# The eps of ten layer normalisations moved into the aggregation of their statistics

## The edit

In the statistics of a normalisation, each group is a count, a mean and count times variance. The statistics tile gets a third group with count 0, mean 0 and count times variance of eps times the width, written once at the start on GpSimd (there is one tile for each of the two eps). `bn_aggr` then takes three groups, and the separate addition of eps is gone; `bn_aggr` has a second wait, for those constants. The power reads the variance out of the aggregate. In the first normalisation and the one after the experts one power works on both tiles, after the second aggregate. `tile0_first` is gone and `staggered` takes its place. In the router the counts times variance of the two groups and eps are summed into the third group, the two are set to zero, and then the aggregates run. In the normalisation at the end of the attention block the steps `ieps` and `oeps` drop out of the order.

```diff
 def norm_steps(before=(), ends=("apply",), order=abreast):
-    return [(f"{n}{t}", 1) for n, t in order((*before, "stats", "aggr", "eps"))] + [...]
+    return [(f"{n}{t}", 1) for n, t in order((*before, "stats", "aggr"))] + [...]
...
-        st = sb("st", [P, T, 6])
+        st = {eps: sb(f"st{n}", [P, T, 9]) for n, eps in enumerate((1e-5, 1e-12))}
         mv = sb("mv", [P, T, 2])
-        ve = sb("ve", [P, T])
...
-        mix_pool = Steps(sem("mix_pool"), ("rk", 1), ("rq", 1), ("rstd", T))
+        mix_pool = Steps(sem("mix_pool"), ("rk", 1), ("rq", 1), ("rstd", 1))
...
-        x2_pool = Steps(sem("x2_pool"), ("rstd", T), ("x2b", 1))
+        x2_pool = Steps(sem("x2_pool"), ("rstd", 1), ("x2b", 1))
...
-            "istats0 iaggr0 ieps0 igain0 istats1 iaggr1 iapply0 ieps1 ostats0 igain1 oaggr0 oeps0 "
-            "iapply1 ostats1 oaggr1 oeps1 oapply0 oapply1").split()]
+            "istats0 iaggr0 igain0 istats1 iaggr1 iapply0 ostats0 igain1 oaggr0 "
+            "iapply1 ostats1 oaggr1 oapply0 oapply1").split()]
...
-                nc.vector.bn_stats(st[:, t, :], src[t]).then_inc(steps.sem, 1)
+                nc.vector.bn_stats(st[eps][:, t, 0:6], src[t]).then_inc(steps.sem, 1)
 
             def aggr(t):
                 dve.wait_ge(steps.sem, steps.after(f"{tag}stats{t}"))
-                nc.vector.bn_aggr(mv[:, t, :], st[:, t, :]).then_inc(steps.sem, 1)
-
-            def with_eps(t):
-                dve.wait_ge(steps.sem, steps.after(f"{tag}aggr{t}"))
-                nc.vector.tensor_scalar(ve[:, t:t + 1], mv[:, t, 1:2], eps, None, ALU.add).then_inc(steps.sem, 1)
+                dve.wait_ge(set_pool.sem, set_pool.after("eps3"))
+                nc.vector.bn_aggr(mv[:, t, :], st[eps][:, t, :]).then_inc(steps.sem, 1)
...
         def norm_apply(dve, steps, src, dst, power, t, tag=""):
-            dve.wait_ge(power.sem, power.after(tag + "rstd", t))
+            dve.wait_ge(power.sem, power.after(tag + "rstd", min(t, power.count[tag + "rstd"] - 1)))
...
         def norm_power(pool, steps, vec, tag=""):
-            for t in range(T):
-                pool.wait_ge(vec.sem, vec.after(f"{tag}eps{t}"))
-                nc.gpsimd.tensor_tensor(rs[:, t:t + 1], ve[:, t:t + 1], minus_half[:, 0:1], ALU.pow).then_inc(steps.sem, 1)
+            n = T // steps.count[tag + "rstd"]
+            for t in range(0, T, n):
+                pool.wait_ge(vec.sem, vec.after(f"{tag}aggr{t + n - 1}"))
+                nc.gpsimd.tensor_tensor(rs[:, t:t + n], mv[:, t:t + n, 1], minus_half[:, 0:n], ALU.pow).then_inc(steps.sem, 1)
...
                 for t in range(T):
-                    nc.vector.bn_stats(rst[:, t, :], hidden[t]).then_inc(route_vec.sem, 1)
-                for t in range(T):
-                    after("stats", t)
+                    nc.vector.bn_stats(rst[:, t, 0:6], hidden[t]).then_inc(route_vec.sem, 1)
+                after("stats", T - 1)
+                dve.wait_ge(set_pool.sem, set_pool.after("eps4"))
+                nc.vector.scalar_tensor_tensor(out=rst[:, :, 8], in0=rst[:, :, 2], scalar=1e-6 * R, in1=rst[:, :, 5],
+                                               op0=ALU.add, op1=ALU.add).then_inc(route_vec.sem, 1)
+                after("spread")
+                nc.vector.tensor_scalar(rst[:, :, 2:6:3], rst[:, :, 2:6:3], 0.0, None, ALU.mult).then_inc(route_vec.sem, 1)
+                after("cleared")
+                for t in range(T):
                     nc.vector.bn_aggr(rmv[:, t, :], rst[:, t, :]).then_inc(route_vec.sem, 1)
-                after("aggr", T - 1)
-                nc.vector.tensor_scalar(rve[:], rmv[:, :, 1], 1e-6, None, ALU.add).then_inc(route_vec.sem, 1)
...
             def with_gain(t):
+                dve.wait_ge(m.sem, m.after(f"iaggr{t}"))
...
+            nc.gpsimd.memset(rstat[0][:, :, 6:8], 0.0).then_inc(set_pool.sem, 1)
+            for eps in (1e-5, 1e-12):
+                nc.gpsimd.memset(st[eps][:, :, 6:8], 0.0).then_inc(set_pool.sem, 1)
+                nc.gpsimd.memset(st[eps][:, :, 8:9], eps * D).then_inc(set_pool.sem, 1)
```

More of the change, by code:

```diff
@@ L83, in __init__ @@
     def __init__(self, sem, *steps):
-        self.sem, self.first, self.n = sem, {}, 0
+        self.sem, self.first, self.count, self.n = sem, {}, dict(steps), 0
         for name, count in steps:
@@ L106, in staggered @@
     return sorted(((n, t) for n in names for t in range(T)), key=lambda x: names.index(x[0]) + 1.5 * x[1])
[L109 to L113, removed]
 def norm_steps(before=(), ends=("apply",), order=abreast):
-    return [(f"{n}{t}", 1) for n, t in order((*before, "stats", "aggr", "eps"))] + [(f"{n}{t}", 1) for t in range(T) for n in ends]
+    return [(f"{n}{t}", 1) for n, t in order((*before, "stats", "aggr"))] + [(f"{n}{t}", 1) for t in range(T) for n in ends]
 def handed_pe(i):
@@ L193, in build @@
         hn = sb("hn", [P, T, R])
-        rstat = (sb("rst", [P, T, 6]), sb("rmv", [P, T, 2]), sb("rve", [P, T]), sb("rrs", [P, T]))
+        rstat = (sb("rst", [P, T, 9]), sb("rmv", [P, T, 2]), sb("rrs", [P, T]))
         hT = sb("hT", [R, N])
@@ L269, in build @@
         w3_scaled = sem("w3_scaled")
-        set_pool = Steps(sem("set_pool"), *[(name, 1) for name in ("mean_of", "half", "ones", "pads", "x2pad", "warm",
+        set_pool = Steps(sem("set_pool"), *[(name, 1) for name in ("mean_of", "half", "eps4", "eps0", "eps1", "eps2", "eps3", "ones", "pads", "x2pad", "warm",
                                                                    "offset", "centred")])
@@ L283, in build @@
         route_act = Steps(sem("route_act"), ("gelu", 1), ("lead", 1), ("wT", 1))
-        route_vec = Steps(sem("route_vec"), ("stats", T), ("aggr", T), ("eps", 1), ("norm", T), ("best", T), ("which", T),
+        route_vec = Steps(sem("route_vec"), ("stats", T), ("spread", 1), ("cleared", 1), ("aggr", T), ("norm", T), ("best", T), ("which", T),
                           ("less", 1), ("whichf", 1), ("first", T), ("apart", T), ("both", T), ("twice", T), ("weight", 1),
@@ L299, in build @@
         conv_vec = Steps(sem("conv_vec"), ("tap1", TAPS), ("q_bias", 1), ("tap2", len(VEC2)), ("both", 1), ("q_bias_sw", 1),
-                         *norm_steps(before=("sum",), ends=("apply", "kv"), order=tile0_first))
+                         *norm_steps(before=("sum",), ends=("apply", "kv"), order=staggered))
         conv_pool = Steps(sem("conv_pool"), ("tap1", TAPS - 1), ("tap2", len(pool2) - 1), ("rstd", T))
@@ L306, in build @@
         att_vec = [Steps(sem(f"att_vec{i}"), ("k0", 3), ("k1", 3), ("kmh", 1), ("q0", 2), ("qc1", 1), ("kvm", 1), ("qs1", 1),
-                         ("den", 1), ("z", 1), *norm_steps(before=("oz", "sum"), order=tile0_first,
+                         ("den", 1), ("z", 1), *norm_steps(before=("oz", "sum"), order=staggered,
                                                            ends=("apply", "kv") if i + 1 < L else ("apply",))) for i in range(L)]
@@ L333, in stats @@
                     ready(t)
-                nc.vector.bn_stats(st[:, t, :], src[t]).then_inc(steps.sem, 1)
+                nc.vector.bn_stats(st[eps][:, t, 0:6], src[t]).then_inc(steps.sem, 1)
             def aggr(t):
                 dve.wait_ge(steps.sem, steps.after(f"{tag}stats{t}"))
-                nc.vector.bn_aggr(mv[:, t, :], st[:, t, :]).then_inc(steps.sem, 1)
-            def with_eps(t):
-                dve.wait_ge(steps.sem, steps.after(f"{tag}aggr{t}"))
-                nc.vector.tensor_scalar(ve[:, t:t + 1], mv[:, t, 1:2], eps, None, ALU.add).then_inc(steps.sem, 1)
-            return {tag + "stats": stats, tag + "aggr": aggr, tag + "eps": with_eps}
+                dve.wait_ge(set_pool.sem, set_pool.after("eps3"))
+                nc.vector.bn_aggr(mv[:, t, :], st[eps][:, t, :]).then_inc(steps.sem, 1)
+            return {tag + "stats": stats, tag + "aggr": aggr}
         def norm_apply(dve, steps, src, dst, power, t, tag=""):
-            dve.wait_ge(power.sem, power.after(tag + "rstd", t))
+            dve.wait_ge(power.sem, power.after(tag + "rstd", min(t, power.count[tag + "rstd"] - 1)))
             nc.vector.tensor_scalar(dst[:, t, :], src[t], mv[:, t, 0:1], rs[:, t:t + 1], ALU.subtract, ALU.mult).then_inc(steps.sem, 1)
@@ L994, in _ @@
             number = router[:, ROUTER["number"]]
-            rst, rmv, rve, rrs = rstat
+            rst, rmv, rrs = rstat
             hidden = [route_bank[:, t * R:(t + 1) * R] for t in range(T)]
@@ L1178, in _ @@
             normalise(dve, m, sums, xhat, 1e-12, conv_pool, (conv_sum,), conv_summed, then=kv_scaled_by(0, m, conv_pe),
-                      order=tile0_first)
+                      order=staggered)
             cos_t, sin_t = (tokens(late[:, LATE[n]]) for n in ("cos_t", "sin_t"))
@@ L1331, in _ @@
                 if e == 2:
-                    pool.wait_ge(route_vec.sem, route_vec.after("eps"))
-                    nc.gpsimd.tensor_tensor(rstat[3][:], rstat[2][:], minus_half[:, 0:T], ALU.pow).then_inc(route_pool.sem, 1)
```

(2 more changed lines are left out.)

## The program it belongs to

```python
def _layernorm(x, axis=-1, eps=1e-05):
    m = jnp.mean(x, axis=axis, keepdims=True)
    v = jnp.var(x, axis=axis, keepdims=True)
    return (x - m) / jnp.sqrt(v + eps)
...
# in the router of _L0_ffn_ref
h = (h - mu) * jax.lax.rsqrt(var + LN_EPS) * ln_scale + ln_bias      # LN_EPS = 1e-06
...
# in _L1_attn_ref
def layernorm(x, g, b):
    ...
    return (x - m) / jnp.sqrt(v + EPS_LN) * g + b                    # EPS_LN = 1e-12
...
h = layernorm(h + x, ln0_g, ln0_b)            # after two convolutions
for i in range(Wq.shape[0]):                  # 4 linear-attention layers, each ends in a layernorm
    h = linear_attention(h, Wq[i], bq[i], Wk[i], bk[i], Wv[i], bv[i], lnA_g[i], lnA_b[i])
f = gelu(h @ W1 + b1) @ W2 + b2
return layernorm(f + h, ln2_g, ln2_b)
...
x = L0_attn_x                                 # (8, 256, 128)
x = _layernorm(x + _L0_attn_ref(x, ...))
x = _layernorm(x + _L0_ffn_ref(x, ...))       # 8 experts, top 2
x = _layernorm(x + _L1_attn_ref(x, ...))
x = _layernorm(x + _L1_ffn_ref(x, ...))       # ternary weights
```

## Baseline

| quantity | before |
|---|---|
| time, median of 3 runs (lowest to highest) | 129.41 us (129.23 to 129.95) |
| the profiled execution: its time | 129.3 us |
| the profiled execution: its span, slowest core (all cores) | 127.5 us (126.8 to 127.5) |
| TensorE products busy | 118.2 us, 93% |
| VectorE busy | 90.9 us, 71% |
| ScalarE busy | 75.5 us, 59% |
| GpSimd busy | 43.2 us, 34% |
| the chain that ended last, by engine | TensorE 72%, VectorE 13%, GpSimd 6%, issue 3%, DMA 3%, ScalarE 1% |
| granted TensorE clock, mean per core | 0.994 to 1.000 |

### Its profile

The page is one execution under the profiler, slowest core; times in us unless marked ns, Lnnn a source line. Parts: engine busy times, 40 slices in busy tenths (PEclk is TensorE's granted clock), DMA queues, the critical chain, the costliest instruction groups (busy, mean ns, idle before and its releaser), DMA issues.

```text
span 127.5 us, 2582 instructions; the slowest of 8 cores (126.8 to 127.5 us)
## 1 busy us (share of the span) xinstructions
PE 118.2 (93%) x892; PEld 109.2 (86%) x892; DVE 90.9 (71%) x313; ACT 75.5 (59%) x189; POOL 43.2 (34%) x65
## 2 busy tenths in 40 slices
PE   6977999999999999999997999999999996999980
PEld 6875999999999999988994978779797995999970
DVE  0088165434999989867849989899998986887032
ACT  4442776637556379658963868777592921873220
POOL 5035629935475200034635333150423051000011
PEclk9999999999999999999999999999999999999999
DMA  3799994742499995000000000000000000000001
GB/s 116 166 308 312 337 333 172 247 137 120 158 293 281 333 339 245 0 0 3 5 3 0 0 0 3 0 5 0 3 0 0 5 0 0 0 0 5 0 0 41
DMA packets 2463, 12.66 MB, mean 99 GB/s; under 512 B 273, under 2 KB 657, under 8 KB 2194
## 3 DMA queue, kind: packets, MB, share of 16 engines
q1 hardware_dynamic: 2450, 12.49, 30.8%
HBM read 12.36 MB, written 0.13 MB: 98 GB/s over the span
## 4 chain that ended last, share of the span: by engine, by line
PE 72%; DVE 13%; POOL 6%; issue 3%; DMA 3%; ACT 1%; POOLq 0%
PE bank L478 11%; PE bank L377 11%; PE bank L382 10%; PE bank L378 10%; POOL rs L365 4%; PE bank L606 4%; PE bank L637 3%; PE bank L613 3%; PE bank L371 3%; DVE st L334 3%; DMA first<-in_first 3%; DVE xhat L349 2%; PE bank L662 2%; PE bank L690 2%; PE bank L696 1%
## 5 line engine op out<-in xcount | busy, mean ns | idle before, releaser
L365 POOL TENSOR_TENSOR rs<-ve,minus_half 128x1 f32<-128x1 f32 x20 | 11.6, 583 | 56.6 <-DVE ve L342 56.4
L1108 DVE SCALAR_TENSOR_TENSOR p<-bank,router,g 128x256 f32<-128x256 f32 x32 | 15.4, 480 | 11.4 <-ACT g L819 10.1
L819 ACT ACTIVATE g<-bank,router 128x256 f32<-128x256 f32 x32 | 15.0, 473 | 13.3 <-PE bank L382 13.3
L377 PE MATMUL bank<-x1hi,w1hi 128*128 128x256 f32 x64 | 20.9, 326 | 0.4 <-ACT x1hi L771 0.4
L1325 POOL TENSOR_TENSOR w1lo<-expert,w1hi 128x512 fp32r<-128x512 f32 x14 | 17.6, 1278 | 9.9 <-ACT w1hi L765 9.8
L478 PE MATMUL bank<-expert,p 128*128 128x128 f32 x128 | 19.4, 276 | 0.0
L382 PE MATMUL bank<-x1lo,w1hi 128*128 128x256 f32 x64 | 18.2, 284 | 0.0
L378 PE MATMUL bank<-x1hi,w1lo 128*128 128x256 f32 x64 | 18.1, 283 | 0.0
L478 PEld LDWEIGHTS bank<-expert,p 128*128 128x128 f32 x128 | 16.9, 191 | 0.2
L387 PE MATMUL bank<-mean_of 128*128 128x128 f32 x98 | 14.8, 295 | 1.0 <-POOL minus_half L1308 1.0
L387 PEld LDWEIGHTS bank<-mean_of 128*128 128x128 f32 x98 | 13.8, 213 | 1.0 <-POOL minus_half L1308 1.0
(11 more groups left out here) (206 smaller groups left out, 284.1 us busy)
## 6 DMA issues: line engine op xcount, KB each, us to landing
expert<-in_expert SPq DMA_DIRECT2D x7, 768.0 KB, 9.5
tern<-in_tern SPq DMA_DIRECT2D x1, 2816.0 KB, 20.0
att_w<-in_att_w SPq DMA_DIRECT2D x1, 1536.0 KB, 11.1
late<-in_late SPq DMA_DIRECT2D x1, 887.5 KB, 14.5
expert<-in_expert SPq DMA_DIRECT2D x1, 512.0 KB, 6.6
first<-in_first SPq DMA_DIRECT2D x1, 256.0 KB, 3.4
second<-in_second SPq DMA_DIRECT2D x1, 256.0 KB, 3.1
expert<-in_expert SPq DMA_DIRECT2D x1, 256.0 KB, 7.2
```

Of the source, the lines that this page charges most:

```text
L365: nc.gpsimd.tensor_tensor(rs[:, t:t + 1], ve[:, t:t + 1], minus_half[:, 0:1], ALU.pow).then_inc(steps.sem, 1)
L377: nc.tensor.matmul(dst, whi, xhi, start=start, stop=False)
L819: nc.scalar.activation(g[:, s % 2, :], gate_bank[s % 2][:, 0:N], ACT.Gelu_apprx_tanh, bias=router[:, at:at + 1]).then_inc(moe_gelu, 1)
L1108: nc.vector.scalar_tensor_tensor(out=p[:, e % 2, j, :], in0=up_bank[s % 2][:, 0:N], scalar=router[:, at:at + 1], in1=g[:, s % 2, :], op0=A ...
```

## Measured

Run time went down by 0.85%.

The changed kernel takes 128.44 us (median of 10 runs, 128.10 to 128.68) against 129.32 for the kernel before on the same chips; the ratio is 0.9915, with a 95% interval of 0.9894 to 0.9935. By the ratio that is 1.1 us less (0.84 to 1.37). (A disturbed run of the kernel before, 142.99 us, is not in the ratio.) The profiled execution has a span of 126.7 us on its slowest core (125.6 to 126.7 over the cores).

The account below looks back on a forecast made before the run. The prediction took the serial chain of waits through ten normalisations to bound the kernel. Savings of 2.05 us less 0.3 for the second waits and third groups left 1.75: 127.7 us, range 126.8 to 128.5.

Parts of the forecast that it names:

- Without eps the power starts 0.27 us after the aggregate instead of 0.45: Convolution's normalisation and four attention layers: the power starts 0.18 us sooner in each, 0.9 us in all.
- At the end 0.2: Last normalisation: eps to power is the same 0.24 us, so dropping eps saves another 0.2 us.
- at the end of the attention block 0.35: End of the attention block: two normalisations in a row save 0.35 us together.
- 0.3 us to be taken off for the second wait and the third group of each aggregate: Every aggregate on the path: second wait and third group cost 0.03 us each, 0.3 us in all.
- the rival by which the longer aggregate costs 0.25 us at each place: All ten places: longer aggregate costs more than the eps step it replaces, about 129.9 us; chance of slower 0.03.
- In the first normalisation 0.45: First normalisation: one two-column power spares the second apply's wait; with both eps steps gone, 0.45 us saved.
- with the two eps gone: First normalisation: removing both tiles' eps steps, together with the shared power, was put at 0.45 us saved.
- After the experts 0.15: Normalisation after the experts: the same gain meets TensorE's own filler and turns, so only 0.15 us saved.
- The chain of waits passes through all ten, so a step taken out there moves the end: All ten normalisations: steps wait in series while TensorE runs filler, so removals shorten the kernel; sum 2.05 us before costs.

## Afterwards

### Why the prediction was right in its direction and its mechanism, and wrong in three sizes

The main cause of the gain is that ten normalisations stand on the path, one behind the other, and each lost its step of adding eps. With the shared power alone, and the eps steps kept, the kernel took 129.38 us, a ratio of 1.002 (0.9991 to 1.0049) to the kernel before. With the eps steps gone and a power for each tile as before, it took 128.00, a ratio of 0.9887 (0.9838 to 0.9935). The whole change took 128.44 us, a ratio of 0.9915 (0.9894 to 0.9935), so the shared power added nothing. Wherever the powers stayed one for each tile, a step that left is worth 0.15 to 0.24 us. Forecast were 127.7 us, 126.8 to 128.5: the time lies at the upper edge, with a gain of 1.1 us by the ratio where 1.75 was forecast.

Point by point:

- *Without eps the power starts 0.27 us after the aggregate instead of 0.45, 0.18 less in each of five places (convolution, four attention layers).* Right, though the stage of the convolution gave more than its share. The power starts 0.27 after the aggregate, and the stages are shorter by 0.24 (convolution), 0.17, 0.18, 0.15 and 0.18 us (attention layers; the last is what the end of the block leaves of 0.48), 0.92 in all against 0.9.
- *At the end 0.2, at the end of the attention block 0.35.* Right: 0.18 and 0.30. With the eps steps put back there alone, the end took 2.67 us again instead of 2.49, and the last attention layer with the end of the block 15.79 instead of 15.49.
- *0.3 us to be taken off for the second wait and the third group of each aggregate, 0.03 at each.* Wrong, and no row stood behind it: the aggregate takes 0.20 us instead of 0.18, and the 0.27 us from its start to the power's, as forecast, already holds both. Nothing was to be taken off, and the rival by which the longer aggregate costs 0.25 us at each place falls with it.
- *In the first normalisation 0.45.* Mis-sized: 0.27. The step "with the two eps gone" failed. Both tiles' steps go abreast, so the shared power waits for the second aggregate, which ends hardly earlier than the first eps did: from the start of the statistics to the power it is 0.79 us on the slowest core, 0.83 before. And the power was priced at 0.70 us alone, but runs beside a VectorE split of weights that reads two operands from SBUF, and takes 1.04. The prediction had the 1.59 us of the two powers in its rows and did not ask why they were not twice 0.55: the first of them took 1.07, beside the same split. With a power for each tile and eps gone the stage gave 0.20 us (3.34 instead of 3.54).
- *After the experts 0.15.* Mis-sized: 0.01 (3.19 us to the first convolution product before, 3.18 after). The first tile's apply waits for the second aggregate and for two columns, and comes later than before, not earlier. With a power for each tile that stretch takes 3.02 us, so eps alone was worth 0.17 here and the shared power lost it.
- *The chain of waits passes through all ten, so a step taken out there moves the end.* Too simple in two places. The larger statistics tiles moved nearly all tiles behind them by 96 bytes, and the feed-forward stage became 0.21 us longer (15.77 instead of 15.56 on all cores). With the statistics tiles put behind all others and the rest at their old places, the stage took 15.56 again, with every step of the change in place, and the kernel 127.75 us (ratio 0.9894, 0.9863 to 0.9924). And an early start of the experts can be lost to their weights. Core 0 of the changed kernel starts its first expert product at 11.83 us and then ScalarE waits, in its order ahead of the next gate, to convert the third expert's weights, which have not landed; core 1 starts at 12.48 and does not wait. By the second output product the 0.65 us between them are 0.22. At the median core this costs nothing: from the first expert product to the second output product it is 4.71 us before and 4.72 after.

Timeline of core 0 of the changed kernel, the conversion of the third expert's weights on ScalarE, held by their transfer, and the first two output products:

```profile
14.87 0.62 ACT L756 CAST w1hi<-expert 128x512 fp32r<-128x512 f32 x1 [1.05 <-DMA expert<-in_expert]
...
15.38 0.61 PE L469 MATMUL bank<-expert,p 128*128 128x128 f32 x4
...
16.97 0.50 PE L469 MATMUL bank<-expert,p 128*128 128x128 f32 x3
```

The same on core 1, where nothing is waited for:

```profile
14.36 0.61 ACT L756 CAST w1hi<-expert 128x512 fp32r<-128x512 f32 x1
...
16.03 0.60 PE L469 MATMUL bank<-expert,p 128*128 128x128 f32 x4
...
17.19 0.27 PE L469 MATMUL bank<-expert,p 128*128 128x128 f32 x1
```

That the split on VectorE stretches the power is shown by cores on which it came late. In a run of the changed kernel with an unused tile of 32 bytes behind the statistics tiles, core 4 got its first expert's weights late, so the power began first:

```profile
9.32 0.69 POOL L357 TENSOR_TENSOR rs<-mv,minus_half 128x2 f32<-128x2 f32 x1 [2.14 <-DVE mv L333]
9.40 0.69 DVE L970 TENSOR_TENSOR w1lo<-expert,w1hi 128x512 fp32r<-128x512 f32 x1 [0.16 <-ACT w1hi L757]
```

On core 1 of the same execution the split began first:

```profile
9.66 0.65 DVE L970 TENSOR_TENSOR w1lo<-expert,w1hi 128x512 fp32r<-128x512 f32 x1
...
9.82 1.03 POOL L357 TENSOR_TENSOR rs<-mv,minus_half 128x2 f32<-128x2 f32 x1 [2.15 <-DVE mv L333]
```

The power took 0.69 us in the one and 1.03 in the other, and core 4 needed 2.93 us from its statistics to the first expert product where the other cores needed 3.28. A power of one column shows the same: in the kernel before with only the new places and the constants added, the first power took 0.56 us on core 7, where it began 0.32 us ahead of the split, and 1.07 on the others, where the split began 0.03 us ahead. The Trainium skill, "SBUF — State Buffer", says in its section "Who interferes with whom" that a VectorE instruction with two inputs in SBUF contends with a GpSimd instruction that reads SBUF, and in its section "SBUF: two separate sides" that the one that starts first holds the shared port pair for its whole length. The trace agrees for the power that starts second (1.03 us). It does not for the split that starts second: that took 0.69 us against 0.65, not 0.6 us more.

The terms as measured are 0.92 + 0.18 + 0.30 + 0.27 + 0.01 = 1.68 us; less 0.21 in the feed-forward stage and 0.22 in the experts' stage leaves 1.25, inside the 0.84 to 1.37 of the ratio. The sum of the normalisations alone, 1.68 us against 1.75 forecast, is close in part by luck: the 0.3 us taken off without need stands against 0.32 too much for the two shared powers. What the forecast had no term for is the 0.43 us lost in stages that the change did not touch.

The 0.22 is the loosest of them: that stage spreads by 0.7 us between the cores of one execution. The traces say where it lies. From the first expert product to the second output product, where the weights are waited for, the median core takes 4.71 us in the kernel before, 4.72 in the changed kernel and 5.09 in the changed kernel with the old places (the statistics tiles behind all others). From there to the statistics it takes 37.14, 37.36 and 37.21. So the loss in the changed kernel is not the wait for weights but the pace of the products behind it, and what kept the stage at 42.30 us with the old places is the wait: there the first expert product starts earlier, at 11.78 us instead of 12.28 (medians), and the weights hold up what follows. The pace has a few values: a round of 16 products between two output products takes about 1.147, 1.160 or 1.167 us, keeps its value until the engine waits, and can have another one behind the wait, on one core of one kernel. In the median round it is 1.166 to 1.167 on seven cores of the changed kernel, 1.158 to 1.162 on all eight with the old places, and 1.147 to 1.166 in the kernel before. So the places bear on it, but they are not all of it; what picks the value stays open.

### What to carry to other kernels

A small step between two engines on a serial path is worth its whole length plus its hand-over, here 0.18 us, in every place where nothing else is waited for; count the places, and take the price from the starts of the neighbours, which already hold waits and sizes. Joining two small instructions into one is worth less than it looks where the first result alone could release the next step: the joined one waits for the last input, here 0.16 us for the pair. When a change alters the size of a tile that is allocated early, put the new tile behind the others first, and compare the untouched stages too: a stage whose instructions did not change can still become longer.

### What the runs showed of the hardware that was not expected

In one stretch the pace of TensorE's fp32r products depends on where tiles lie in SBUF, by shifts far below the size of a tile. The second hidden product of the feed-forward stage, 48 products of 256 columns, took 5.90 us in the three kernels with the old places and 6.10 in the six with nearly all tiles behind the statistics 96 or 128 bytes farther, on all 8 cores each time; that is 0.20 / 48 = 4 ns a product, spread evenly (behind the first ones the starts lie 113 to 114 ns apart on core 0 of the kernel before, and 117 to 119 in the changed one). The granted clock was 1.00 in that stretch in the kernel before and in the changed one, and the first hidden product took 5.46 to 5.47 us in all of them. Which tile's place matters, and by what rule, was not tried; multiples of 64 bytes are not it here. In the experts' stage the pace changes from wait to wait on one core as well, between 1.147 and 1.167 us for 16 products, so a place is not the only thing that sets it.

A power on GpSimd that waits behind a two-operand VectorE instruction grew from 0.69 to 1.03 us, and the VectorE instruction that starts 0.08 us behind such a power hardly grew at all, 0.65 to 0.69.
